# A graph-attention layer with LayerNorm on one core: the edge rows of the last two tiles joined to their tiles' sums, the single steps of the edge path placed anew, and two pieces of x loaded ahead of an adjacency tile

**Profile.** How to read it: one execution, slowest core, us unless ns; L and a number is a source line. 1 busy time by engine, 2 the same in 40 slices (tenths; PEclk the granted TensorE clock), 3 DMA queues, 4 the chain that set the end, 5 groups by cost and what they waited for, 6 DMA issues and landing times.

```text
span 164.9 us, 2595 instructions
## 1 busy us (share of the span) xinstructions
PE 139.5 (85%) x850; PEld 63.0 (38%) x850; DVE 109.4 (66%) x337; ACT 72.9 (44%) x174; POOL 83.7 (51%) x89
## 2 busy tenths in 40 slices
PE   6978999699999999999999996799999099994100
PEld 2432334244444444444444442264444055451100
DVE  3487799784598585969687769990579826644500
ACT  0375677527865678267466444616020413210200
POOL 1677787777777777777777777820022020000020
PEclk9999999999999999999999999789999959999555
DMA  5999999999999999999999998103001030001100
GB/s 141 258 291 317 383 322 240 193 204 267 242 197 279 215 219 280 273 235 296 205 201 234 310 259 204 53 4 127 0 4 32 2 129 4 0 4 64 70 16 0
DMA packets 19177, 27.92 MB, mean 169 GB/s; under 512 B 4268, under 2 KB 8748, under 8 KB 19160
## 3 DMA queue, kind: packets, MB, share of 16 engines
q1 hardware_dynamic: 11304, 17.00, 40.5%
q10 hardware_dynamic: 5200, 10.49, 26.4%
q0 software_dynamic: 2656, 0.23, 1.9%
HBM read 23.45 MB, written 4.27 MB: 168 GB/s over the span
## 4 chain that ended last, share of the span: by engine, by line
PE 59%; DVE 18%; DMA 9%; ACT 4%; issue 3%; SPq 2%; ACTq 1%; POOLq 1%; DVEq 0%
PE ps L595 27%; PE ps L601 26%; DMA xs<-in_x_dram 9%; DVE area L1153 3%; PE cps L668 2%; DVE maskT L891 2%; DVE yy L920 2%; ACT xh L479 2%; ACT xl L484 1%; DVE stats L925 1%; DVE wT L1076 1%; SPq L299 1%; PE cps L630 1%; PE eb L649 1%; ACTq L299 1%
## 5 line engine op out<-in xcount | busy, mean ns | idle before, releaser
L399 POOL DMA_INDIRECT adjv<-in_adj_dram,key_i x79 | 79.4, 1005 | 27.5 <-issue 23.8
L595 PE MATMUL ps<-xh,maskT 128*128 128x512 f16 x256 | 76.5, 385 | 2.7 <-DVE maskT L891 1.9
L601 PE MATMUL ps<-xl,maskT 128*128 128x512 f16 x256 | 76.6, 385 | 1.2 <-ACT xl L484 0.7
L492 ACT ACTIVATE mask<-adjf 128x512 f16<-128x512 f32 x58 | 36.8, 646 | 13.9 <-DMA adjf<-in_adj_dram 13.8
L601 PEld LDWEIGHTS ps<-xl,maskT 128*128 128x128 bf16 x256 | 25.0, 99 | 33.2 <-ACT xl L484 2.0
L595 PEld LDWEIGHTS ps<-xh,maskT 128*128 128x128 f16 x256 | 23.4, 99 | 32.1 <-DVE maskT L891 4.7
L891 DVE STREAM_TRANSPOSE maskT<-mask 128x1024 f32<-128x1024 f32 x16 | 19.9, 1243 | 9.9 <-ACT mask L492 9.7
L505 ACT ACTIVATE yb<-yy,shift,rstd 128x512 f32<-128x512 f32 x16 | 13.0, 814 | 17.2 <-DVE shift L932 17.2
L499 ACT ACTIVATE std<-mv 128x1 f32<-128x1 f32 x16 | 3.2, 203 | 30.2 <-DVE mv L927 21.9
L920 DVE SCALAR_TENSOR_TENSOR yy<-xs,kx,ps 128x512 f32<-128x512 f32 x16 | 11.9, 744 | 4.1 <-PE ps L601 3.2
L725 PE MATMUL ps<-calm 128*128 128x512 f16 x48 | 13.4, 439 | 1.2 <-DVE calm L837 1.2
(11 more groups left out here) (160 smaller groups left out, 87.3 us busy)
## 6 DMA issues: line engine op xcount, KB each, us to landing
adjf<-in_adj_dram ACTq DMA_DIRECT2D x32, 256.0 KB, 9.7
adjf<-in_adj_dram SPq DMA_DIRECT2D x32, 256.0 KB, 11.3
out_dram<-yb SPq DMA_DIRECT2D x7, 512.0 KB, 7.7
xs<-in_x_dram ACTq DMA_DIRECT2D x3, 512.0 KB, 15.5
xs<-in_x_dram SPq DMA_DIRECT2D x3, 512.0 KB, 16.3
adjv<-in_adj_dram,key_i POOLq DMA_INDIRECT x79, 4.9
yy<-in_L_gnn_Wq_dram SPq DMA_DIRECT2D x4, 256.0 KB, 10.5
yy<-in_L_gnn_Wk_dram SPq DMA_DIRECT2D x4, 256.0 KB, 15.7
```

Of the source, the lines that this page charges most:

```text
L399: pool.indirect_dma_start(out=out_, out_offset=None, in_=table, in_offset=bass.IndirectOffsetOnAxis(ap=index, axis=0)).then_inc(S[done], 16)
L492: ins = a.activation(by_word(t, q), columns(t, q), ACT.Copy, accum_out=parts[:, t, q:q + 1])
L595: ins = mm(ps[t % PB][:, :], maskT[:, t % TB, c, :, b], xh[:, 2 * c + b, :], start=(c == 0 and b == 0), stop=False)
L601: ins = mm(ps[t % PB][:, :], maskB[:, t % TB, c, :, b], xl[:, 2 * c + b, :], start=False, stop=(c == C - 1 and b == 1))
```

**Starting point.**

| what | value |
|---|---|
| median of three runs | 166.54 us |
| the profiled execution's own time / its span | 166.67 us / 164.9 us |
| TensorE matmul busy | 139.5 us (85%) |
| VectorE / ScalarE / GpSimd busy | 109.4 / 72.9 / 83.7 us |
| TensorE's share of the chain that ended last | 59% |
| adj gathers (79), median from issue to landing | 4.9 us |
| final indirect scatter, from issue to landing | 2.2 us |

**Reference program.**

```python
# x: 2048 x 512 fp32; adj: 2048 x 2048 of 0 and 1, ones on the diagonal, about 0.2% set elsewhere
# rel_pair_index: 10000 pairs (sub, obj); HEADS = 8, DK = 64
q = (x[sub] @ Wq.T + bq).reshape(-1, HEADS, DK)
k = (x[obj] @ Wk.T + bk).reshape(-1, HEADS, DK)
att = ((q * k).sum(-1) / np.sqrt(DK)).T
scores = zeros((HEADS, n, n)).at[:, sub, obj].set(att)
scores = where(adj == 0, -inf, scores)
scores = scores.at[:, di, di].set(1e-07)
attn = softmax(scores, axis=2)
y = (attn.sum(axis=0) / HEADS) @ x
out = layernorm(x + y)            # over the 512 columns, eps 1e-5
```

**Patch.** The 16 x 128 one-hot rows that pick the sums of edge rows now cover 14 tiles (TS = 14). For the edges whose row lies in tile 14 or 15, new matmuls (place_rows) spread the edges' corrections and coefficients over the tile's rows, and merge_rows adds them to that tile's sum before its LayerNorm. The scatter holds the other edge rows only and waits for the stores of the first 14 tiles. Hooks and VectorE's edge steps move earlier by roughly a tile (the first from tile 11, step 7 to tile 10, step 6); ScalarE casts tiles 14 and 15 earlier. Pieces 2 and 3 of x are loaded ahead of adjacency tile 1, with the split of x and the first matmuls reordered to match.

```diff
@@ load order (SyncE; ScalarE likewise with piece 3)
             for i in range(2):
                 load_x(sp, i, 0)
+            load_x(sp, 2)
             load_half(sp, 1, 0)
-            for i in range(2, XP, 2):
+            for i in range(4, XP, 2):
                 load_x(sp, i)
@@ TensorE, first two tiles
             first_low(0, 1)
-            keep_busy(8)
-            for c in range(2):
+            keep_busy(4)
+            for c in range(2, 4):
+                first_high(0, c)
+                keep_busy(3)
+                first_low(0, c)
+            keep_busy(6)
+            for c in range(4):
                 first_high(1, c)
                 first_low(1, c)
@@ TensorE
+            def place_rows():
+                pe.wait_ge(S["f_coef_done"], 1)
+                pe.wait_ge(S["f_join_done"], 1)
+                for i in range(2):
+                    mm(ea[:, P + 2 * i:P + 2 * i + 2], place[0:SL, i, :], fcoef[0:SL, :], start=True, stop=True)
+                for q in range(A):
+                    for i in range(2):
+                        last = mm(shares(i)[:, q, :], place[R * q:R * (q + 1), i, :], fq[R * q:R * (q + 1), 1, :],
+                                  start=True, stop=True)
+                    last.then_inc(S["f_placed"], 1)
@@ TensorE hooks
-                (11, 7): [lambda: edge_slots(0, C1, "f_act1_done", "f_slot1_done")],
-                (12, 2): [first_edges],
-                (13, 2): [lambda: edge_slots(C1, EC + 1, "f_act2_done", "f_slot2_done")],
-                (13, 4): [second_edges],
-                (13, 6): [spread_edges],
-                (14, 3): [lambda: fold_parts(len(BATCH) - 1)],
-                (14, 5): [lambda: edge_heads(0)],
-                (14, 6): [lambda: edge_heads(1)],
-                (14, 7): [lambda: edge_sums(0, 4)],
-                (15, 0): [lambda: edge_sums(4, 8)],
-                (15, 1): [lambda: edge_sums(8, 12)],
-                (15, 2): [lambda: edge_sums(12, 14)],
-                (15, 4): [over_heads],
-                (15, 6): [edge_rows],
-                (15, 7): [lambda: edge_sums(14, 15)],
+                (10, 6): [lambda: edge_slots(0, C1, "f_act1_done", "f_slot1_done")],
+                (11, 2): [first_edges],
+                (12, 3): [lambda: edge_slots(C1, EC + 1, "f_act2_done", "f_slot2_done")],
+                (12, 4): [lambda: fold_parts(len(BATCH) - 2)],
+                (12, 5): [second_edges],
+                (12, 7): [spread_edges],
+                (13, 1): [lambda: fold_parts(len(BATCH) - 1)],
+                (13, 7): [lambda: edge_heads(0)],
+                (14, 0): [lambda: edge_heads(1)],
+                (14, 1): [lambda: edge_sums(0, 4)],
+                (14, 2): [lambda: edge_sums(4, 8)],
+                (14, 3): [lambda: edge_sums(8, 12)],
+                (14, 4): [lambda: edge_sums(12, T - 2)],
+                (14, 6): [over_heads],
+                (14, 7): [edge_rows],
+                (15, 2): [row_means],
+                (15, 3): [place_rows],
...
-            edge_sums(15, T)
-            row_means()
@@ VectorE
+            def merge_rows(i):
+                t = TS + i
+                dve.wait_ge(S["f_placed"], A)
+                fast(v.tensor_copy(mcoef[:, i, :], ea[:, P + 2 * i:P + 2 * i + 2]))
+                fast(v.tensor_scalar(mcoef[:, i, 0:1], mcoef[:, i, 0:1], 1.0, None, ALU.add))
+                v.tensor_scalar(at_last[:, i:i + 1], eps[:, t:t + 1], -1.0, EPS, ALU.mult, ALU.add)
+                fast(v.tensor_tensor(in_last[:, i:i + 1], kx[:, t:t + 1], mcoef[:, i, 0:1], ALU.mult))
+                v.scalar_tensor_tensor(out=eps[:, t:t + 1], in0=at_last[:, i:i + 1], scalar=mcoef[:, i, 1:2],
+                                       in1=eps[:, t:t + 1], op0=ALU.mult, op1=ALU.add)
+                fast(v.scalar_tensor_tensor(out=by_quarter(yy, t), in0=by_quarter(xs, t), scalar=in_last[:, i:i + 1],
+                                            in1=shares(i), op0=ALU.mult, op1=ALU.add))
+                dve.wait_ge(S["mm_done"], t + 1)
+                v.scalar_tensor_tensor(out=yy[:, t, :], in0=ps[t % PB][:, :], scalar=mcoef[:, i, 0:1],
+                                       in1=yy[:, t, :], op0=ALU.mult, op1=ALU.add).then_inc(S["y_done"], 1)
@@ VectorE, order from tile 9's sums on (T = 16)
-            find_active(C1, EC, "adjv2_in", EC2, "f_act2_done")
-            row_scales((T - 4) // OG)
-            plain_sums(T - 4)
...
+            find_active(0, C1, "adjv1_in", C1, "f_act1_done")
+            make_hots(0, C1, "f_slot1_done", "f_hot1_done")
+            row_scales((T - 6) // OG)
+            plain_sums(T - 6)
...
+            plain_sums(T - 5)
+            plain_stats(T - 5)
             find_active(C1, EC, "adjv2_in", EC2, "f_act2_done")
+            transpose_mask(T - 2)
+            plain_scale(T - 5)
+            make_hots(C1, EC, "f_slot2_done", "f_hot2_done")
+            count_mask(T - 1)
+            slots_found()
...
+            plain_sums(T - 3)
+            scores()
+            plain_stats(T - 3)
+            count_chunks()
+            row_counts()
+            row_shares()
+            plain_scale(T - 3)
+            row_weights()
+            join_edges()
+            row_sums()
+            end_rows()
+            merge_rows(0)
+            plain_stats(T - 2)
+            finish_rows()
+            plain_scale(T - 2)
 
-            join_edges()
-            plain_sums(T - 1)
+            merge_rows(1)
             plain_stats(T - 1)
             plain_scale(T - 1)
-            finish_rows()
```

More of the change, by code:

```diff
@@ L74, in gnn_attention_layernorm_kernel @@
     DT = 3
-    OUTS = (T // YB, T // YB + 1)
+    TS = T - OG
+    OUTS = ((TS // OG + 1) // 2, TS // OG // 2)
     BATCH = [(t, t + OG) for t in range(0, T, OG)]
@@ L169, in gnn_attention_layernorm_kernel @@
         picked = area[:, 2048:2048 + P].rearrange("p (a b) -> p a b", a=SA)
-        own_row = area[:, 1536:1536 + T * SL].rearrange("p (t e) -> p t e", t=T)
+        own_row = area[:, 1536:1536 + TS * SL].rearrange("p (t e) -> p t e", t=TS)
         gT = area[:, 0:2 * HT * P].rearrange("p (w k e) -> p w k e", w=2, k=HT)
@@ L190, in gnn_attention_layernorm_kernel @@
         fsame = sb("fsame", [P, SL])
+        place = sb("place", [P, 2, P])
+        in_last = sb("in_last", [P, 2])
+        at_last = sb("at_last", [P, 2])
+        fcoef = sb("fcoef", [P, 2])
+        mcoef = sb("mcoef", [P, 2, 2])
         fuT = sb("fuT", [P, SL])
@@ L256, in gnn_attention_layernorm_kernel @@
         d1 = sb("d1", [P, T])
-        ps = [pb(f"ps{i}", [P, H]) for i in range(PB)]
+        banks = pb("banks", [P, A, H])
+        ps = [banks[:, i, :] for i in range(2)] + [pb(f"ps{i}", [P, H]) for i in range(2, PB)]
+        eb, cps = banks[:, 2, :], banks[:, 3, :]
         ea = pb("ea", [P, H])
-        eb = pb("eb", [P, H])
         fps = pb("fps", [P, H])
-        cps = pb("cps", [P, H])
         fy = cps[:, P:2 * P]
@@ L271, in gnn_attention_layernorm_kernel @@
             f_seg_done f_exp_done f_part_done f_total_done f_w_done f_edges_done f_pick_done f_y_done f_ms_done f_mean_done f_var_done
-            f_std_done f_row_done f_row_out nch_done
+            f_std_done f_row_done f_row_out f_join_done f_coef_done f_placed last_out nch_done
                         hots_done compact_done picked_done chosen_done idx_done sub_rows_in obj_rows_in kb_done keyT_done keyT_used skey_done
@@ L324, in load_x, with shares, by_quarter @@
                 .then_inc(S[f"x_in{i}"], 16)
+        def shares(i):
+            return banks[:, :, (2 + i) * P:(3 + i) * P]
+        def by_quarter(tensor, t):
+            return tensor[:, t, :].rearrange("p (q n) -> p q n", q=A)
         block = ctx.enter_context(nc.Block())
@@ L332, in store_rows @@
                 sp.dma_start(out_tiles[:, lo:hi, :], yb[:, lo % YB:lo % YB + hi - lo, :])\
-                    .then_inc(S[f"out_done{lo // OG % 2}"], 16)
+                    .then_inc(S[f"out_done{lo // OG % 2}" if lo < TS else "last_out"], 16)
             sp.dma_start(pr[:, 0:EW, :], pairs[0:P * EW, :].rearrange("(p c) w -> p c w", p=P))\
@@ L361, in _ @@
             for t in range(T):
+                if t < 2 * A:
+                    load_weights(t // A, t % A)
                 if t + 5 < T:
                     load_half(sp, t + 5, 0)
-                if t < 2 * A:
-                    load_weights(t // A, t % A)
                 if t == 2 * A:
@@ L379, in settled @@
                     sp.wait_ge(S[f"out_done{i}"], 16 * OUTS[i])
+                sp.wait_ge(S["last_out"], 32)
                 sp.wait_ge(S["f_row_out"], 16)
@@ L469, in _ @@
                 load_x(act_e, i, 1)
+            load_x(act_e, 3)
             load_half(act_e, 1, 1)
-            for i in range(3, XP, 2):
+            for i in range(5, XP, 2):
                 load_x(act_e, i)
@@ L527, in _ @@
             low_x(1)
-            cast(1, (0, 1))
+            load_half(act_e, 3, 1)
             high_x(2)
             high_x(3)
```

(121 more changed lines are left out.)

**Forecast.** TensorE's in-order stream was taken to bound the kernel from 33 to 150 us, with a serial tail behind. TensorE's 3.4 us plus the tail's 2.6 less 1.9 for the late last sum gave 4.1 us gained: 162.4 us, range 159.4 to 165.0.

**After the run.** Run time went down by 3.0%.

The changed kernel takes 161.96 us (median of four runs, 159.88 to 162.97) against 166.53 us before (166.04 to 166.67); the ratio is 0.970, interval 0.962 to 0.978. A second comparison on another chip gave 161.90 against 165.40 us, ratio 0.972 (0.963 to 0.981).

A forecast was written before the change was run, and what follows sets the result against it.

The forecast's parts named there:

- The total: Whole kernel: 3.4 us from TensorE's end plus 2.6 from the tail less 1.9 for the late last sum, 4.1 us gained.
- The step on the tail: Behind TensorE's end: the last store, no longer the scatter landing at 159.0 us, ends the kernel at 156.4, 2.6 us sooner.
- the merge's delay: VectorE's merge, statistics and scale steps, about 6.2 us within TensorE's last 4.3 us, make the last sum 1.9 us late.
- The step on the gathers: Tile 10, step 6: needs 68 gathers, the last issued at 91.85 us, landing about 4.9 us later; TensorE stalls 3.7 us.
- The slow clock: TensorE behind the stall at tile 10, step 6: running at a reduced granted clock costs 1.7 us.
- TensorE's sum: TensorE's end: 9.4 - 5.4 - 1.0 + 0.4 = 3.4 us sooner, with tile 10, step 6 reached at about 93.8 us.
- the new places of the hooks: Edge hooks in TensorE's stream: old stalls and slow clocks cost 9.4 us; the later hooks should wait only 1 us together.
- The claim that the wait would swallow what the start brings: First hook: its stall swallows whatever the reordered loads of x win at the start, since the gathers don't start earlier.
- The strongest way to slower: Tiles 12 to 14: VectorE's serial edge steps miss hooks, three TensorE stalls with slow clocks, 5 us more, 167.5 us; slower 0.07.

**Why the prediction held in its total and failed in its parts.**

**Where the time comes from.** The changed kernel is 4.6 us faster (166.53 to 161.96 us). TensorE gives nothing to this: its last tile ends at 151.75 us instead of 149.97. The tail behind it, to the end of the span, shrinks from 14.9 to 8.75 us. The main cause is that the edge rows of the last two tiles are joined to these tiles' sums, so that the indirect scatter of the other edge rows waits neither for the last stores nor for edge rows that need the last tile's sum, and is issued at 152.39 us instead of 156.76. Both waits had to go: in the old kernel the last store had landed at 155.57 us, and the corrected rows were ready at 155.82 us; in the new one they are ready at 151.44 us, also because the edge steps stand earlier. GpSimd ends the program with a drain, and the span ends 8.1 us after the scatter's start in both kernels. With only the wait for the stores put back into the changed kernel (the scatter again behind all of them) it took 170.9 us. What the earlier rows are worth by themselves was not run.

**The total was met by luck.** TensorE's end was forecast 3.4 us sooner than before and came 1.8 us later, an error of 5.2 us; the tail was forecast 0.7 us shorter and became 6.2 us shorter, an error of 5.5 us. The two cancel.

**The step on the tail failed.** I took the scatter's landing (2.2 us) for the end of the old tail, charged the new one with the landing of the last store, and so got 2.6 us. I didn't ask what filled the 5.9 us between the scatter's landing and the end of the old span. Behind the landing of the new kernel's last store (159.91 us) only 0.6 us follow, and this difference of 5.3 us is nearly the whole error. The measured cost was GpSimd's drain: with the scatter of the old kernel replaced by a 0.1 us memset, the span still ran on for 7.2 us and the time fell by only 1.3 us (ratio 0.990). The Trainium skill, "VectorE: DVE Perf Modes", section "The DRAIN you can't avoid", says that the runtime's closing drains are constants of some 12 ns on all five engines; SyncE's took 13 ns here, which agrees, but GpSimd's took 6.9 to 8.1 us in all nine traces, and the measurement decides.

**The size of the merge's delay was about right.** I put the last sum 1.9 us late because VectorE's merge and statistics steps don't fit beside TensorE's last steps. It starts at 153.27 us, 1.5 us after the last matmul, against 0.1 us before, so the delay is 1.4 us.

**The step on the gathers was right in mechanism and too small.** I saw that the first hook, moved to tile 10, step 6, comes before the 68 gathers have landed, but took the median landing of all 79 gathers (4.9 us) for that of the 68th. By the trace's records of landings it came 7.6 us after its issue in the old kernel, where VectorE asked for it only at 103.6 us and nobody waited, and 7.9 us in the new one, and it was issued 1.0 us later. Stall: 3.7 us forecast (3.6 by the figures that it was worked out from), 6.4 measured. The slow clock came as forecast: the granted clock was 0.50 (the 1.2 GHz level) for 4.2 us after the idle stretch, where the old kernel's two idle stretches were followed by 4.5 and 4.7 us at 0.62 and 0.64. By the prediction's way of reckoning it cost 4.2 x 0.50 = 2.1 us, where 1.7 was forecast.

**Two more terms of TensorE's sum were off.** The stream comes to tile 10, step 6 about 1.1 us later than the 93.8 us that were forecast; tile 2 already starts at 34.4 us, before at 33.1. And the new places of the hooks save less than forecast even without the stall at the first one: with 12 of the 79 gathers left out nothing waits there, and TensorE still needed 49.0 us from tile 10, step 6 to its end, against 56.2 us in the old kernel. That is 7.2 us saved, where 9.4 - 1.0 + 0.4 = 8.8 us were forecast for the same stretch. Which part of these 8.8 us was too large stays open.

**That the wait for the gathers holds TensorE is shown.** With 12 of the 79 gathers left out and every other step in place the kernel took 153.8 us, 8.1 us less than the changed kernel on the same chip (161.9 us), and TensorE ended 8.1 us sooner than in the changed kernel's trace. In the trace of the changed kernel without its scatter the last gather of the first batch landed 2.1 us sooner; the stall was 3.4 us, no slow clock followed, and TensorE ended at 148.4 us. With a first batch of 62 gathers the stall moved to the second batch, where it was 3.0 us, and TensorE ended at 147.2 us. Several runs of one kernel differ by 1 to 5 us; how much of that comes from the landing of the gathers is not shown, as the old kernel, in which nobody waits for them, varied from 164.2 to 168.8 us on one chip.

**Why the last gather is slow** is only partly shown. In the changed kernel's trace the busy share of the DMA engines was 1.05 to 1.10 in every window from 10 to 100 us. The Trainium skill, "DMA: Bandwidth & Descriptors", section "Anatomy of one DMA", gives a fixed cost of some 2.0 us for a small DMA of GpSimd's; here the scatter, with the DMA engines nearly idle, landed in 2.2 to 2.6 us, which agrees, and the 68th gather, under load, took 7.6 and 7.9 us. That the adjacency loads on the same engines cause the rest fits this, but wasn't tried alone.

**The claim that the wait would swallow what the start brings held.** With the old order of x's loads put back, the time was the same (161.8 against 161.9 us). In these two traces the new order brings TensorE to the first hook at 94.8 instead of 97.5 us, and it leaves at 100.9 instead of 101.4 us. But that there was a gain to swallow is not shown: 2.35 us of the difference are a wait for the mask of tile 3, which the old kernel with the same order of loads doesn't have; it was at this place at 93.8 us.

**The strongest way to slower** (three new stalls at tiles 12 to 14 from VectorE's serial edge steps) did not come: the waits there were 0.28 us at the second compaction and 0.26 us at the projections. (Its 5 us on top of 162.4 give 167.4 us, not 167.5.)

**What to carry to other kernels.**

Look at which engine finishes last, not only at which data lands last. If the end of the span lies several microseconds behind the last landing, read the closing records of each engine, and let GpSimd finish well before the others. When a wait is to be removed, look at what the same instruction waits for besides: here the two conditions of the scatter came within 0.3 us of each other, and freeing it of one alone would have gained next to nothing. Before a consumer is moved earlier, take the landing time of the very transfer it needs, in the stretch where it is issued; a median over all transfers hides the loaded stretch. When one gate (here the last gather of the first batch) holds the stream, gains ahead of it don't count until the gate moves.

**What the runs showed of the hardware that was not expected.**

- GpSimd's closing drain took 8.10 us when the indirect scatter was its last instruction (the scatter's 1.0 us lies within it) and 6.90 us behind a memset, each time with 79 gathers ahead. With 67 gathers and the scatter last it took 7.12 us. So its length is not a constant: 12 gathers less, 1.0 us less. As an estimate from this one pair that is 0.08 us for each, and 0.08 x 82 = 6.6 us for the 82 indirect DMAs of the changed kernel, most of the 6.9 us that remain behind the scatter. No run varied the number alone over a wider range. In the changed kernel without its scatter the drain ran from 135.6 to 142.5 us, hidden, and cost nothing. The other engines' last drains took 0.01 to 0.07 us, but for TensorE's (up to 2.7 us, while its last matmuls ran).
- After 6.4, 6.1 and 3.9 us of idle time TensorE resumed at the low granted clock; after a wait of 3.4 us in one run it didn't. Before the change it was idle for 2.3 us, and the granted clock fell to 0.50 within 0.8 us of its resuming. So the length of the last gap alone does not tell.
- The issue of a gather was held up beside one kind of VectorE operation and not beside another. In the trace before, it took 0.94 us beside a transposition of 1.99 us, and 2.47 us beside the compare of 2.42 us; beside the same compare it took 2.45 us afterwards. The Trainium skill, "SBUF — State Buffer", section "SBUF: two separate sides", says that the port pair shared by VectorE and GpSimd is an exclusive lock held for a whole instruction, which a VectorE operation with two inputs in SBUF takes against a GpSimd operation that reads SBUF; the compare has two such inputs and the transposition one, and these rows agree.

```profile
101.71 1.99 DVE L1076 STREAM_TRANSPOSE wT<-yy 128x1024 f32<-128x1024 f32 x1
...
101.83 0.94 POOL L399 DMA_INDIRECT adjv<-in_adj_dram,key_i  x1 [0.30 <-issue]
...
104.81 2.42 DVE L1020 TENSOR_TENSOR area<-iota_f,slot 128x2176 f16<-128x2176 f32 x1
...
105.58 2.47 POOL L399 DMA_INDIRECT adjv<-in_adj_dram,key_i  x1 [0.30 <-issue]
```
